# Value products of two heads in one 32-row block, in the narrow attentions of a two-layer decoder

## The edit

Heads 2j and 2j+1 of a half now share the 32-row block j. The value tile holds, for each pair of heads, two operands of 32 columns: the even one has values, ones and then zeros, the odd one 16 zeros, then values, ones and zeros. The product of the odd head is accumulated onto that of the even head (start only on the even, stop only on the odd). An item's products fill 256 columns of the bank instead of 512; the copy to `sumsT` and the reads of VectorE follow, and two transposes are made per item instead of four. The number and the shapes of the value products stay as they were.

```diff
-        self.v = sb("v", [TOK, 2, 2, HEADS, 32], span=(first, last))
+        self.v = sb("v", [TOK, 2, 2, HEADS // 2, 2, 32], span=(first, last))
...
-        self.sumsT = sb("sumsT", [128, 2, GROUPS * TOK])
+        self.sumsT = sb("sumsT", [128, 2, 2 * TOK])
...
-        eng.memset(self.buf.v[:, :, :, :, HD:PVW], 1.0)
-        eng.memset(self.buf.v[:, :, :, :, PVW:32], 0.0).then_inc(self.s.ones_ready, 1)
+        even, odd = self.buf.v[:, :, :, :, 0, :], self.buf.v[:, :, :, :, 1, :]
+        eng.memset(even[:, :, :, :, HD:PVW], 1.0)
+        eng.memset(odd[:, :, :, :, 16 + HD:16 + PVW], 1.0)
+        eng.memset(even[:, :, :, :, PVW:32], 0.0)
+        eng.memset(odd[:, :, :, :, 0:16], 0.0)
+        eng.memset(odd[:, :, :, :, 16 + PVW:32], 0.0).then_inc(self.s.ones_ready, 1)
...
-        for h in range(8):
-            g, j = 2 * half + h // QUADS, h % QUADS
-            last = pe.matmul(self.bank_pv[32 * j:32 * j + 32, g * TOK:(g + 1) * TOK],
-                             self.buf.v[0:self.KL, p % 2, u, QUADS * g + j, :], self.buf.probsT[0:self.KL, chunk % 2, h * TOK:(h + 1) * TOK],
-                             start=True, stop=True)
+        for odd in range(2):
+            for j in range(QUADS):
+                h = 2 * j + odd
+                last = pe.matmul(self.bank_pv[32 * j:32 * j + 32, half * TOK:(half + 1) * TOK],
+                                 self.buf.v[0:self.KL, p % 2, u, QUADS * half + j, odd, :],
+                                 self.buf.probsT[0:self.KL, chunk % 2, h * TOK:(h + 1) * TOK],
+                                 start=(odd == 0), stop=(odd == 1))
...
-        for g in range(GROUPS):
+        for g in range(2):
             last = pe.transpose(self.bank_pv[:, g * 128:(g + 1) * 128], self.buf.sumsT[:, u, g * TOK:(g + 1) * TOK],
                                 self.core.ident[:, :])
...
-        act.copy(self.buf.sumsT[:, u, :], self.bank_pv).then_inc(self.s.sumsT_ready, 1)
+        act.copy(self.buf.sumsT[:, u, :], self.bank_pv[:, 0:2 * TOK]).then_inc(self.s.sumsT_ready, 1)
...
-        by_head = self.bank_pv.rearrange("p (h d) -> p h d", h=HEADS)
+        by_head = self.bank_pv[:, 0:2 * TOK].rearrange("p (h d) -> p h d", h=HEADS)
...
-        dve.tensor_copy(self.buf.v[0:self.KL, p % 2, :, :, 0:HD],
-                 self.bank_front[0:self.KL, 0:2 * C].rearrange("p (u h d) -> p u h d", u=2, h=HEADS)).then_inc(self.s.v_ready, 1)
+        row = 2 * 2 * (HEADS // 2) * 2 * 32
+        to = bass.AP(tensor=self.buf.v, offset=(p % 2) * (row // 2),
+                     ap=[[row, self.KL], [64, HEADS], [32 + 16, 2], [1, HD]])
+        dve.tensor_copy(to, self.bank_front[0:self.KL, 0:2 * C].rearrange("p (b s d) -> p b s d", s=2, d=HD)).then_inc(
+            self.s.v_ready, 1)
```

## The program it belongs to

```python
qkv = (x @ w_qkv.T).reshape(B, N, 3, H, D)                  # H = 16, D = 8, N = 128
q, k, v = (jnp.transpose(qkv, (2, 0, 3, 1, 4))[i] for i in range(3))
scores = jnp.einsum('bhqd,bhkd->bhqk', q, k) * scale
scores = scores + compute_bias(N, N, rel_bias_table)
attn = jax.nn.softmax(scores, axis=-1)
out = jnp.einsum('bhqk,bhkd->bhqd', attn, v)
out = jnp.transpose(out, (0, 2, 1, 3)).reshape(B, N, C)     # C = 128
return out @ w_proj.T + b_proj
```

## Baseline

| | us |
|---|---|
| median of 3 runs (lowest, highest) | 451.88 (451.18, 455.81) |
| profiled execution, span of its slowest core | 451.8 |
| TensorE matmul busy (PE) | 409.3 (91%) |
| TensorE weight load busy (PEld) | 347.9 (77%) |
| VectorE busy (DVE) | 337.7 (75%) |
| ScalarE busy (ACT) | 235.5 (52%) |
| GpSimd busy (POOL) | 131.5 (29%) |

### Profiler output for the unedited kernel

How to read it: one execution, slowest core, us unless ns; L and a number is a source line. 1 busy time by engine, 2 the same in 40 slices (tenths; PEclk the granted TensorE clock), 3 DMA queues, 4 the chain that set the end, 5 groups by cost and what they waited for, 6 DMA issues and landing times.

```text
span 451.8 us, 9631 instructions; the slowest of 8 cores (446.1 to 451.8 us)
## 1 busy us (share of the span) xinstructions
PE 409.3 (91%) x3601; PEld 347.9 (77%) x3601; DVE 337.7 (75%) x885; ACT 235.5 (52%) x357; POOL 131.5 (29%) x192
## 2 busy tenths in 40 slices
PE   1689998989999998889999999999999999988984
PEld 0557786768798987779999999778888888775664
DVE  7479778969786876854776885888888777684875
ACT  1248884462635555452223334477776877875332
POOL 5501081012323364210376542510110111213432
PEclk9999999999999999989999999999999999997599
DMA  6501320000440000020321002022021101100001
GB/s 163 161 19 36 56 55 1 1 8 1 127 162 1 2 1 0 26 46 1 64 73 41 1 1 47 2 49 55 14 43 37 38 8 24 30 1 2 1 13 35
DMA packets 24234, 16.33 MB, mean 36 GB/s; under 512 B 8955, under 2 KB 22587, under 8 KB 23804
## 3 DMA queue, kind: packets, MB, share of 16 engines
q1 hardware_dynamic: 24188, 15.72, 14.3%
HBM read 9.70 MB, written 0.54 MB: 23 GB/s over the span
## 4 chain that ended last, share of the span: by engine, by line
PE 72%; DVE 13%; ACT 7%; issue 6%; POOL 0%; POOLq 0%; DVEq 0%; ACTq 0%
PE banks L474 9%; PE banks L1337 6%; PE banks L489 5%; PE banks L1322 3%; PE banks L464 3%; PE banks L1324 3%; PE banks L1323 3%; PE banks L1051 3%; PE banks L1015 3%; PE banks L426 3%; PE banks L428 2%; PE banks L1040 2%; PE banks L1026 2%; PE banks L497 2%; PE banks L1746 2%
## 5 line engine op out<-in xcount | busy, mean ns | idle before, releaser
L128 POOL TENSOR_TENSOR var_eps<-moments,eps_col 128x2 f32<-128x2 f32 x24 | 4.7, 196 | 166.2 <-DVE moments L123 166.2
L1382 ACT ACTIVATE moe_gate<-banks 128x512 f32<-128x512 f32 x32 | 19.1, 597 | 55.6 <-PE banks L1324 55.5
L587 DVE TENSOR_REDUCE narrow_b_row_max<-banks 128x4 f32<-128x512 f32 (+1 forms) x64 | 36.1, 581 | 12.8 <-PE banks L464 12.5
L1448 DVE TENSOR_TENSOR moe_hidden<-moe_gate,banks 128x512 f32<-128x512 f32 x32 | 21.9, 686 | 24.4 <-ACT moe_gate L1382 24.1
L533 ACT COPY narrow_b_probsT<-banks 128x1024 f32<-128x1024 f32 (+1 forms) x32 | 32.3, 1009 | 14.9 <-PE banks L474 14.9
L941 POOL TENSOR_TENSOR cross_probs<-cross_exps,cross_inv_sums 128x616 f32<-128x616 f32 x16 | 19.5, 1219 | 58.9 <-DVE cross_inv_sums L1208 58.9
L1337 PE MATMUL banks<-moe_wd,moe_hidden 128*128 128x128 f32 x256 | 34.5, 278 | 1.6 <-DVE moe_weighted L1432 1.1
L474 PE MATMUL banks<-ident,narrow_b_probs 128*128 128x128 f32 (+1 forms) x256 | 34.2, 276 | 1.5 <-ACT narrow_b_probs L526 1.2
L594 DVE TENSOR_TENSOR narrow_b_shifted<-banks,narrow_b_row_max 128x512 f32<-128x512 f32 (+1 forms) x64 | 35.4, 575 | 0.1
L1337 PEld LDWEIGHTS banks<-moe_wd,moe_hidden 128*128 128x128 f32 x256 | 31.2, 191 | 2.7 <-issue 1.9
L474 PEld LDWEIGHTS banks<-ident,narrow_b_probs 128*128 128x128 f32 (+1 forms) x256 | 28.3, 144 | 5.6 <-ACT narrow_b_probs L526 2.9
(11 more groups left out here) (301 smaller groups left out, 1270.6 us busy)
## 6 DMA issues: line engine op xcount, KB each, us to landing
narrow_a_k_wide<-narrow_a_k_stack SPq DMA_DIRECT2D x16, 128.0 KB, 2.6
narrow_b_k_wide<-narrow_b_k_stack SPq DMA_DIRECT2D x16, 128.0 KB, 2.6
narrow_b_k_wide<-narrow_b_k_stack SPq DMA_DIRECT2D x16, 78.0 KB, 2.1
moe_gate_raw<-in_moe_gate SPq DMA_DIRECT2D x1, 1024.0 KB, 6.5
moe_up_raw<-in_moe_up SPq DMA_DIRECT2D x1, 1024.0 KB, 10.3
moe_wd<-in_moe_down SPq DMA_DIRECT2D x1, 1024.0 KB, 12.9
self_natural<-bias_lines SPq DMA_DIRECT2D x1, 1024.0 KB, 6.0
x_all<-in_x SPq DMA_DIRECT2D x4, 128.0 KB, 4.4
```

Source lines behind the costliest of these rows:

```text
L587: dve.tensor_reduce(self.buf.row_max[:, r % 2, heads], self.banks_score[:, heads, 0:self.KL], AX.X, ALU.max).then_inc(self.s.max_ready, 1)
L1448: dve.tensor_tensor(self.hidden[:, e % 2, :, :], self.gate[:, e % 2, :, :], self.bank_up[e % 2].rearrange("p (f t) -> p f t", f=self.F_TILES),
```

## Expected

The prediction took TensorE to set the pace where the change acts. Gains of 3.2 us (layer 1), 0.7 us (layer 0) and 0.3 us (ScalarE copy) summed to 4.2 us, from 451.9 to 447.7 us, range 445.5 to 450.8.

## On the chip

Run time went down by 0.83%.

| | before | after |
|---|---|---|
| median of 18 runs each, us (lowest) | 453.44 (450.03) | 450.13 (449.27) |
| ratio after / before, 95% interval | | 0.9917 [0.9894, 0.994] |
| span of the slowest core, profiled execution, us | 451.8 | 448.2 |
| TensorE matmul busy, us | 409.3 | 404.1 |
| ScalarE busy, us | 235.5 | 230.6 |

The account below looks back on a forecast made before the run.

Parts of the forecast that it names:

- The term of the transposes: Sum transposes: 48 fewer at 0.11 us, 5.3 us of TensorE time; 3.2 us kept in layer 1, 0.7 us in layer 0.
- TensorE hardly waits there: Layer 1, 16 items: TensorE has almost no waits, so 90% of 3.5 us, 3.2 us, is kept.
- The term of the copy: ScalarE copy, 512 to 256 columns: 5.2 us less ScalarE time, counted as about 0.3 us from drains at stage ends.
- the 0.7 forecast: Layer 0: 40% of 1.8 us of saved TensorE time is kept, 0.7 us.
- a longer wait for ScalarE: Layer 0: TensorE already waits 1.3 and 1.1 us for ScalarE before two kinds of work; arriving earlier, it waits longer.
- The step about the value products: Value products: number and shapes unchanged, so sixteen records should stay at 0.57 us, as blocks j still alternate.
- The way to end slower: Odd head's product can't overlap the even one's: 0.1 us more in each of 96 groups, 457.3 us; over 1% slower 0.06.

## Looking back

### Why the prediction was right, and where its terms were off

- The main cause of the 0.8% is TensorE time: 48 sum transposes fewer, 0.11 us each, in a kernel whose chain is 72% TensorE. From the first softmax of layer 0 to the last copy of transposed heads in layer 1, on cores whose clock stayed full, the kernel before took 387.9 us and the one after 384.6 us, 3.3 us less. With two transposes per item put back, and nothing else, it took 387.4 us, which gives back 2.8 of the 3.3 us, and the whole kernel 0.999 of the time before. With the 512-column copy put back alone it took 385.2 us, which gives back 0.6 us, too little for the ratio to tell (0.9915 against 0.9917).
- The total was right. Forecast was a gain of 4.2 us, to 447.7 us with 445.5 to 450.8 as range; measured was 450.13 us where the kernel before took 453.44, a gain of 3.8 us (2.7 to 4.8) on the 451.9 us that the forecast began from. The time itself came near the upper end: of the 2.4 us that it lies over 447.7 us, 1.6 us are the kernel before, whose median was 451.9 us in the 3 runs known then and 453.4 us in 18.
- The term of the transposes was too large. The prediction kept 90% of 3.5 us in layer 1 and 40% of 1.8 us in layer 0, 3.9 us. Putting them back cost 2.8 us: the layer 1 stage moved by 2.5 us (130.8 to 133.3), 71% of the 3.5, and layer 0 by 0.2 to 0.6 us (86.4 to 86.6 us became 86.8 to 87.0). In layer 1 the faster TensorE ran into waits: 0.2 and 0.3 us more for ScalarE's copy of the transposed probabilities and 0.3 us for VectorE's read of the shared bank, 0.8 us in all, which went away when the transposes were put back. "TensorE hardly waits there" was true of the kernel before and not quite of the one after. With eight transposes per item, 10.6 us added in layer 1, 83% came through, and with two added ahead of the value products, 3.5 us, 94%, so the share depends on where the time is taken.
- The term of the copy was too small. The prediction gave the 5.2 us of ScalarE time 0.3 us, from the drains, and 0.6 us were measured: the long copy alone cost 0.8 us in layer 1 (130.8 to 131.6) and gave 0.4 us back between the layers. The engine is 52% busy, but the copy stands between TensorE's products and its transposes: TensorE's wait for it in layer 1 fell from 0.9 to 0.7 us, and one for another ScalarE copy behind it from 0.5 to 0.3 us. The two errors, 1.1 us too much and 0.3 us too little, lie on opposite sides and partly cancel, which is luck.
- Layer 0 gave 0.6 us of the 0.7 forecast (87.2 to 86.6), but the reason given, a longer wait for ScalarE, is the smaller part of what happened. TensorE's idle time in that layer grew by 0.8 us. The waits for ScalarE's copy of the transposed probabilities grew from 1.3 to 1.5 us; two for VectorE, which the prediction didn't name, grew from 0.7 to 1.0 us and from 0.3 to 0.5 us. Of 5.3 us added to TensorE in that layer by eight transposes per item only 2.4 us came through.
- Not forecast: the wide attention and the experts between the layers, which are not touched, took 167.3 to 167.4 us instead of 167.0 to 167.1. With the 512-column copy back they took 166.9 to 167.1 us, and with four or eight transposes 167.3 to 167.4, so it goes with the copy and its smaller tile and not with the transposes, nor with the three more memsets, which the kernel with the long copy has too; why is open.
- The step about the value products held. An item's sixteen records per half took 0.64 us from first to last with the odd head accumulated onto the even one, and 0.65 us without. Only where a group starts an item did it begin up to 0.07 us later behind what stands ahead of it, which is the wait for VectorE and not the accumulation. The way to end slower, 0.1 us more for each group and 457.3 us in all, didn't occur. It was also priced at twice its size: three attentions of 8 items with two halves make 48 groups and not 96, so 4.8 us and 452.5 us.
- What a transpose costs is the step to the next start, 0.11 us, and not its row's 272 ns. The Trainium skill, "TensorE: Matmul & The Clock Gate", section "Part 4: PE-mode transpose", reports about 275 ns for one in a kernel, next to a figure for bf16, and that access latency dominates it. The trace agrees with the duration, in float32; what part of it is latency no run here shows. The 48 removed rows of 272 ns add up to 13 us, but the most they could give is 48 steps, 5.3 us, and 3.8 us were measured, the copy's part included.

### What to carry to other kernels

Where the output of small heads is padded to 32-row blocks and then transposed, pack two heads into a block by accumulating into it: the products cost the same, and what comes behind them halves. Price a removed matmul by the step to the next start in the chain, then ask stage by stage how much slack TensorE has. A shorter copy on a half-idle engine can still be worth something, here 0.6 us for 5.1 us less of it, if it stands between two pieces of TensorE work. And compare stages on cores whose clock stayed full before believing a small difference of the whole.

### What the runs showed of the hardware

The time is that of the slowest of eight cores, and in the profiled executions the slowest core is one whose TensorE clock fell. Stretches of core 5 of the kernel before (us from start to end, length, busy time of each engine, then the granted clock, where 0.5 is the 1.2 GHz level and 1.0 the 2.4 GHz one, DMA share and GB/s):
```profile
28.00:410.00 382.00, 363.49 (x3367) 315.93 (x3367) 295.23 (x756) 216.54 (x319) 104.31 (x150) 1.00 0.13 32
410.00:430.00 20.00, 17.96 (x97) 11.00 (x96) 11.44 (x44) 7.02 (x18) 8.03 (x14) 0.66 0.01 2
```
The same stretches of core 3 of the same execution:
```profile
28.00:410.00 382.00, 363.66 (x3386) 315.41 (x3385) 295.55 (x756) 217.81 (x320) 105.29 (x151) 1.00 0.14 32
410.00:430.00 20.00, 16.11 (x105) 10.91 (x105) 14.42 (x58) 7.35 (x20) 9.37 (x17) 1.00 0.00 1
```
The program is the same, and up to 410 us core 5 is 19 matmuls behind (3367 against 3386): in 196 to 204 us its granted clock averaged 0.79 and core 3's 1.00, and its part between the layers took 168.5 us instead of 167.1. In the drain of the last attention, where TensorE works in pieces with waits between them, one core's granted clock averages 0.66 and the other's 1.00. Their spans are 451.8 and 446.7 us. Of the kernel with eight transposes, the slowest core (7) kept its clock there; it had lost it for a shorter time before, with 0.79 in 176 to 184 us and 0.76 in 405 to 412 us:
```profile
410.00:430.00 20.00, 17.60 (x162) 12.69 (x161) 12.40 (x51) 9.89 (x19) 5.62 (x10) 0.99 0.01 2
```
Over all comparable runs, the mean span of the slowest and of the fastest core was:

| kernel (runs) | slowest core | fastest core | difference |
|---|---|---|---|
| before (28) | 452.5 | 446.3 | 6.2 |
| change, four transposes (10) | 451.7 | 445.8 | 5.9 |
| change, 512-column copy (9) | 448.9 | 444.6 | 4.3 |
| change, eight transposes (9) | 457.4 | 454.9 | 2.5 |
| change, two transposes elsewhere (9) | 451.3 | 447.6 | 3.7 |

The kernel with eight transposes is 8.6 us behind the kernel before on the fastest cores but only 4.9 us behind on the slowest: it loses less to the clock (the mean granted clock of its slowest core is 0.988, that of the kernel before 0.980), and that brings its ratio under the 1.018 that its stages say (395.9 against 387.9 us from first to last mark, 8.0 us). In the same way the one with two transposes elsewhere is 1.3 us slower than before on the fastest cores and 1.2 us faster on the slowest. What decides when a core's clock falls was not tried; that the kernels differ in it is measured, the reason is open. Of the change itself (17 runs, from another set than these) the slowest core took 448.1 us and the fastest 442.9, a difference of 5.2 us, so the clock accounts for at most about 1 us of its gain (6.2 less 5.2, from two sets of runs), and the cores with a full clock show 3.3 us without it. The fastest core isn't always one with a full clock: with the 512-column copy every core of the profiled execution had a mean of 0.994 or less, so that row can't be read in this way.
